# Routing, norm and last result cut into shorter chains, and each expert's tokens taken as three groups, then four

## What was changed

The layer norm's chain has 11 links instead of 14, by multiplying twice in one instruction. The sigmoid of the first 30 batches moves into the end of the attention stage, and routing does it for the last two alone. The first tries are constants copied ahead of the transposed scores. ScalarE makes 10 of the 32 one-hot rows of expert 0's list instead of 8. The `b1` load moves into routing; expert 0's gates are computed after its row numbers, at the start of the experts stage, and its gathers read the row numbers directly, ahead of the copies. Each expert's chunks have three and four groups instead of four and three. The last group of the last expert adds its low product and its scaled bias apart, and one VectorE instruction then scales and finishes it instead of two VectorE instructions and one of ScalarE.

```diff
                 p, yb = b % 2, y[:].bitcast(I32)
-                dve.wait_ge(ln, 14 * b + k + 1)
+                dve.wait_ge(ln, 11 * b + k + 1)
                 elif k == 1:
-                    ins = dve.tensor_scalar(var[:], mv[:, 1:2], EPS, None, ALU.add)
+                    ins = dve.tensor_scalar(nvh[:], mv[:, 1:2], EPS, -0.5, ALU.add, ALU.mult)
                 elif k == 2:
-                    ins = dve.tensor_scalar(yb, var[:].bitcast(I32), 1, None, ALU.logical_shift_right)
+                    ins = dve.tensor_scalar(yb, nvh[:].bitcast(I32), 0x7FFFFFFF, 1, ALU.bitwise_and, ALU.logical_shift_right)
                 elif k == 3:
-                    ins = dve.tensor_scalar(yb, yb, -1.0, float(0x5f3759df), ALU.mult, ALU.add)
-                elif k == 13:
+                    ins = dve.tensor_scalar(yb, yb, -1.0, float(0x5f3759df - (1 << 22)), ALU.mult, ALU.add)
+                elif k == 10:
                     ins = dve.tensor_scalar(x2[p][:], x1[p][:], mv[:, 0:1], y[:], ALU.subtract, ALU.mult)
-                elif k % 3 == 1:
-                    ins = dve.tensor_tensor(yy[:], y[:], y[:], ALU.mult)
-                elif k % 3 == 2:
-                    ins = dve.scalar_tensor_tensor(yy[:], yy[:], -0.5, var[:], ALU.mult, ALU.mult)
+                elif k % 2 == 0:
+                    ins = dve.tensor_scalar(yy[:], y[:], y[:], nvh[:], ALU.mult, ALU.mult)
                 else:
                     ins = dve.scalar_tensor_tensor(y[:], yy[:], 1.5, y[:], ALU.add, ALU.mult)
-                ins.then_inc(x2_ready if k == 13 else ln, 1)
+                ins.then_inc(x2_ready if k == 10 else ln, 1)
...
+                if m == B:
+                    dve.wait_ge(ahead, 2)
+                    dve.reciprocal(of_batches(T.S[:], 0, AHEAD), of_batches(T.en[:], 0, AHEAD)).then_inc(ahead, 1)
+                    dve.wait_ge(ahead, 3)
+                    src, dst = split_in_two(T.S[:], T.Sr[:], 0, AHEAD)
+                    for h in range(2):
+                        dve.tensor_scalar(dst[:, h], src[:, h], 2.0 ** 64, 2.0 ** -62, ALU.mult, ALU.max)
...
+                if m == B - 1:
+                    dve.wait_ge(lg_copied, AHEAD)
+                    dve.tensor_scalar(of_batches(T.en[:], 0, AHEAD), logits_of(T.lg[:], 0, AHEAD), -87.0, None, ALU.max)\
+                       .then_inc(ahead, 1)
+                    dve.wait_ge(ahead, 1)
+                    dve.wait_ge(far_exp, 1)
+                    dve.tensor_scalar(of_batches(T.en[:], 0, AHEAD), of_batches(T.en[:], 0, AHEAD), 1.0, None, ALU.add)\
+                       .then_inc(ahead, 1)
...
     link(7, dve.tensor_copy(T.rt[:].rearrange("p c g -> p (c g)"), pR[:, 0:5 * NG]))
     wait(dve, T.idx_ready, at(2, 0))
     link(8, dve.scalar_tensor_tensor(T.idx[:], T.rt[:, 0, :], float(LQ), T.rt[:, 4, :], ALU.mult, ALU.add))
+    if gates:
+        list_gates(dve, T, at)
+
+
+def list_gates(dve, T, at):
+
+    def link(k, ins):
+        ins.then_inc(T.listing, 1)
+        dve.wait_ge(T.listing, at(LISTING, k))
+
     link(9, dve.tensor_tensor(T.gate[:], T.rt[:, 1, :], T.rt[:, 2, :], ALU.add))
     link(10, dve.tensor_tensor(T.gate[:], T.gate[:], T.rt[:, 3, :], ALU.add))
...
+            sp.dma_start(T.b1raw[:], b1.rearrange("e (c p) -> (e c) p", p=128)).then_inc(T.b1_loaded, 16)
+            sp.wait_ge(T.b1_loaded, 16)
             sp.wait_ge(T.w_loaded, 32)
 
...
+AHEAD = B - 2
+
+
+def of_batches(ap, b0, b1):
+    return ap.rearrange("p (e b) -> p e b", e=NE)[:, :, b0:b1]
+
+
+def logits_of(ap, b0, b1):
+    return ap.rearrange("p (b e) -> p e b", e=NE)[:, :, b0:b1]
+
+
+def split_in_two(src, dst, b0, b1):
+    return (src.rearrange("p (e q h) -> p h e q", e=NE, h=2)[:, :, :, b0 // 2:b1 // 2],
+            dst.rearrange("p (h e q) -> p h e q", h=2, e=NE)[:, :, :, b0 // 2:b1 // 2])
...
             act.wait_ge(v, 1)
-            act.activation(en[:].rearrange("p (e b) -> p e b", e=NE), en[:].rearrange("p (e b) -> p e b", e=NE), ACT.Exp, scale=-1.0)\
-               .then_inc(act_done, 1)
+            act.activation(of_batches(en[:], AHEAD, B), of_batches(en[:], AHEAD, B), ACT.Exp, scale=-1.0).then_inc(act_done, 1)
             act.wait_ge(factors_set, 14 + FINE)
             act.activation(pF[:, 0:12], factors[:].rearrange("p a b -> p (a b)"), ACT.Copy).then_inc(factors_in, 1)
...
-            for b in range(n):
-                ins = act.activation(apart[:, b], T.iota_l[:], ACT.Abs, scale=-1.0, bias=T.place_e[:, 1, 3 * n + b:3 * n + b + 1])
+            for b in range(ROWS_ACT):
+                c = B - ROWS_ACT + b
+                ins = act.activation(apart[:, b], T.iota_l[:], ACT.Abs, scale=-1.0, bias=T.place_e[:, 1, c:c + 1])
             ins.then_inc(far, 1)
             act.wait_ge(far, 1)
-            act.activation(T.L[3][:], apart[:], ACT.Relu, scale=-1.0, bias=ones[0:LQ, 0:1]).then_inc(last_rows, 1)
+            act.activation(T.L[2][:, n - (ROWS_ACT - n):n], apart[:, 0:ROWS_ACT - n], ACT.Relu, scale=-1.0, bias=ones[0:LQ, 0:1])
+            act.activation(T.L[3][:], apart[:, ROWS_ACT - n:ROWS_ACT], ACT.Relu, scale=-1.0, bias=ones[0:LQ, 0:1])\
+               .then_inc(last_rows, 1)
             act.activation(T.spot[:], pP[0:LQ, 0:EB], ACT.Copy).then_inc(T.spot_set, 1)
 
...
 
-            link(dve.tensor_scalar(en[:].rearrange("p (e b) -> p e b", e=NE), T.lg[:].rearrange("p (b e) -> p e b", e=NE),
-                                   -87.0, None, ALU.max))
+            late = of_batches(en[:], AHEAD, B)
+            link(dve.tensor_scalar(late, logits_of(T.lg[:], AHEAD, B), -87.0, None, ALU.max))
             dve.wait_ge(act_done, 1)
-            link(dve.tensor_scalar(en[:], en[:], 1.0, None, ALU.add))
-            link(dve.reciprocal(S[:], en[:]))
-
-            link(dve.tensor_scalar(Sr[:].rearrange("p (h c) -> p h c", h=2), S[:].rearrange("p (c h) -> p h c", h=2),
-                                   2.0 ** 64, 2.0 ** -62, ALU.mult, ALU.max))
-
+            link(dve.tensor_scalar(late, late, 1.0, None, ALU.add))
+            link(dve.reciprocal(of_batches(S[:], AHEAD, B), late))
+            src, dst = split_in_two(S[:], Sr[:], AHEAD, B)
+            link(dve.tensor_scalar(dst[:, :, :, 0], src[:, :, :, 0], 2.0 ** 64, 2.0 ** -62, ALU.mult, ALU.max))
+
+            link(dve.memset(held[0][:, 3:4], 2.0 ** -62))
+            dve.wait_ge(factors_in, 2)
+            link(dve.tensor_copy(tries, pF[:, 0:3]))
             dve.wait_ge(pe_done, 1)
             link(dve.tensor_copy(ST[:], pT[:, 0:2 * LQ]))
-
-            link(dve.memset(held[0][:, 3:4], 2.0 ** -62))
-            dve.wait_ge(factors_in, 2)
-            link(dve.tensor_scalar(tries, pF[:, 0:3], held[0][:, 3:4], None, ALU.mult))
 
             def counts():
                 for j in range(3):
...
 
-    CHUNK = [(0, 4), (4, NG)]
+    CHUNK = [(0, 3), (3, NG)]
+    N0, N1 = CHUNK[0][1], NG - CHUNK[0][1]
...
+                    def gathers(rows):
+                        for g in range(NG):
+                            pool.indirect_dma_start(out=ex[:, g, :], out_offset=None, in_=xn,
+                                                    in_offset=bass.IndirectOffsetOnAxis(ap=rows[:, g:g + 1], axis=0))\
+                                .then_inc(gathered[0 if g < CHUNK[0][1] else 1], 16)
+
+                    if not live(0):
+                        wait_alone(pool, T.listing, 8, passed)
+                        gathers(T.idx)
                     wait_alone(pool, T.listing, count(i, r, 1, LISTING, LISTING), passed)
                     pool.tensor_copy(idx[p][:], T.idx[:]).then_inc(T.idx_ready, 1)
                     pool.tensor_copy(gate[p][:], T.gate[:]).then_inc(T.idx_ready, 1)
-                    wait_alone(pool, T.idx_ready, count(i, r, 1, 2, 2), passed)
-                    wait_alone(pool, xt_ready, count(i, r, 0, 4, 4), passed)
-                    for g in range(NG):
-                        pool.indirect_dma_start(out=ex[:, g, :], out_offset=None, in_=xn,
-                                                in_offset=bass.IndirectOffsetOnAxis(ap=idx[p][:, g:g + 1], axis=0))\
-                            .then_inc(gathered[0 if g < CHUNK[0][1] else 1], 16)
+                    if live(0):
+                        wait_alone(pool, T.idx_ready, count(i, r, 1, 2, 2), passed)
+                        wait_alone(pool, xt_ready, count(i, r, 0, 4, 4), passed)
+                        gathers(idx[p])
                 if live(0):
 
                     wait_alone(pool, added, count(i, r, -1, 16 * NG, 16 * NG), passed)
                     for g in range(NG):
-                        wait_alone(pool, y_done, count(i, r, 0, NG, g + 1), passed)
+                        if not live(1) and g == NG - 1:
+                            wait_alone(pool, last_done, 1, passed)
+                        else:
+                            wait_alone(pool, y_done, count(i, r, 0, NG, g + 1), passed)
```

(120 more changed lines are left out.)

## The computation

```python
x = x + tanh(g_xattn) * xattn(layernorm(x), ctx)     # 32 batches x 112 rows x 256; 16 heads, 375 keys
xt = layernorm(x).reshape(3584, 256)
S = sigmoid(xt @ Wg).T                               # 8 experts
G, I = top_k(S, 896)                                 # each expert takes its 896 best tokens
ex = xt[I]
hid = gelu(einsum('ekh,ehf->ekf', ex, W1) + b1)      # 256 -> 1024
out = (einsum('ekf,efh->ekh', hid, W2) + b2) * G
x = x + tanh(g_ffn) * zeros.at[I].add(out)
```

## The kernel as it stood

| | before |
|---|---|
| median of three runs | 942.27 us |
| profiled execution | 937.3 us, span 935.6 us |
| granted TensorE clock, mean over the span | 0.961 |
| TensorE, VectorE, ScalarE busy | 91%, 74%, 65% |
| first instructions of routing | 531.0 us |
| first instructions of the experts stage | 580.6 us |
| first product of an expert | 592.4 us |

### One profiled run, no edit

The page is one execution under the profiler, slowest core; times in us unless marked ns, Lnnn a source line. Parts: engine busy times, 40 slices in busy tenths (PEclk is TensorE's granted clock), DMA queues, the critical chain, the costliest instruction groups (busy, mean ns, idle before and its releaser), DMA issues. The chain is left out here.

```text
span 935.6 us, 22405 instructions
## 1 busy us (share of the span) xinstructions
PE 848.9 (91%) x8448; PEld 675.5 (72%) x8448; DVE 691.4 (74%) x1926; ACT 611.7 (65%) x1312; POOL 234.0 (25%) x212
## 2 busy tenths in 40 slices
PE   5898999999999999999998402999999999999995
PEld 3555777777777777777776201888888889898884
DVE  7786888888888888888886586678676767674551
ACT  2766787787887887877866111657484857658471
POOL 5750000000000000000000241166474646554404
PEclk9999999999999999999999755999999999999998
DMA  8735566566575576575521300335436152534303
GB/s 191 189 77 132 124 164 151 131 165 144 136 168 143 136 169 144 135 169 142 121 72 42 103 8 15 128 70 134 109 73 137 45 134 50 141 88 111 34 6 40
DMA packets 96210, 104.63 MB, mean 112 GB/s; under 512 B 11744, under 2 KB 92272, under 8 KB 96112
## 3 DMA queue, kind: packets, MB, share of 16 engines
q1 hardware_dynamic: 84128, 88.50, 37.5%
q0 software_dynamic: 10752, 14.69, 9.3%
q10 hardware_dynamic: 1232, 0.12, 0.2%
HBM read 39.60 MB, written 14.68 MB: 58 GB/s over the span
## 5 line engine op out<-in xcount | busy, mean ns | idle before, releaser
L430 DVE TENSOR_REDUCE a_nm<-a_pS 112x1 f32<-112x375 f32 x512 | 268.4, 544 | 53.6 <-PE a_pS L656 50.9
L286 ACT ACTIVATE a_P<-a_pT 128x448 f32<-128x448 f32 x258 | 135.6, 546 | 43.4 <-PE a_pT L650 43.0
L656 PE MATMUL a_pS<-a_kst,a_qst 96*112 96x375 bf16 x512 | 158.4, 330 | 3.1 <-DVE a_nm L430 2.9
L1548 PE MATMUL e_p<-w2hl,e_hh 128*128 128x512 f32 x448 | 159.7, 397 | 0.0
L650 PEld LDWEIGHTS a_pT<-a_qst,a_kst 98*128 98x128 bf16 x1536 | 105.9, 98 | 57.4 <-issue 13.4
L650 PE MATMUL a_pT<-a_qst,a_kst 98*128 98x112 bf16 x1536 | 139.1, 213 | 3.2 <-issue 1.6
L1550 PE MATMUL e_p<-w2hl,e_hl 128*128 128x256 f32 x448 | 125.1, 279 | 0.0
L294 ACT ACTIVATE a_kp<-a_pK,a_bk 128x375 bf16<-128x375 f32 x180 | 103.1, 573 | 28.4 <-PE a_pK L688 28.0
L1079 POOL MEMSET r_factors<- 128x1 f32 x12 | 0.5, 103 | 468.4 <-POOLq L62 468.2
L1357 POOL DMA_INDIRECT out_dram<-e_y,e_idx x56 | 89.3, 1595 | 111.4 <-ACT e_y L1396 105.8
L1440 DVE TENSOR_TENSOR e_hl<-e_hid,e_hh 128x384 fp32r<-128x384 f32 (+1 forms) x128 | 77.8, 623 | 47.3 <-ACT e_hh L1389 46.2
(11 more groups left out here) (220 smaller groups left out, 1532.2 us busy)
## 6 DMA issues: line engine op xcount, KB each, us to landing
a_kst<-a_kp SPq DMA_DIRECT2D x192, 192.0 KB, 3.6
w<-in_L_ffn_W_dram SPq DMA_DIRECT2D x16, 1024.0 KB, 6.6
a_qst<-a_qp SPq DMA_DIRECT2D x96, 112.0 KB, 3.5
a_craw<-in_ctx_dram SPq DMA_DIRECT2D x32, 128.0 KB
a_room<-in_x_dram SPq DMA_DIRECT2D x8, 448.0 KB, 5.9
a_xb<-in_x_dram SPq DMA_DIRECT2D x32, 112.0 KB, 2.9
out_dram<-a_x SPq DMA_DIRECT2D x32, 112.0 KB, 1.9
xn_scratch<-a_x SPq DMA_DIRECT2D x32, 112.0 KB, 2.1
```

Source lines behind the costliest of these rows:

```text
L286: act.activation(P[(4 * b + quad) % 3][:, c, :], pT[u % 2][:, 0:4 * LQ], ACT.Exp).then_inc(exp_done, 1)
L430: dve.tensor_reduce(nm[:, h:h + 1], pS[h % 2][0:LQ, 0:LK], AXX, ALU.max, negate=True).then_inc(s_used, 1)
L656: pe.matmul(pS[h % 2][0:LQ, 0:LK], q_of(b, slice(0, ROWS), h), kst[b % 4][0:ROWS, h, 0:LK], start=True, stop=True).then_inc(s_ready, 1)
L1548: pe.matmul(p2[g % 2][:], hh[:, f, rows], T.w2hl[r % 2][:, f].rearrange("p q d -> p (q d)"), start=(f == 0), stop=(f == 7), skip_group_che ...
```

## On the chip

The kernel needs nearly the same time, 0.32% less.

The changed kernel takes 938.38 us, the median of 20 runs (934.63 to 941.11), against 940.61 us for the kernel before (20 runs); the ratio is 0.9968, with a 95% interval of 0.9957 to 0.9979. It is faster by 0.32%, some 3.0 us by this ratio, which is taken over all the runs (the two medians are 2.2 us apart); 6.7 us were forecast. The two profiled executions have spans of 935.6 and 934.0 us, so their traces have to account for 1.6 us.

The account below looks back on a forecast made before the run. Single chains were taken to bound the kernel where the change acts, TensorE elsewhere. Terms of 0.6 + 2.6 + 0.6 + 0.3 + 2.1 + 0.5 + 1.0 = 7.7 us, less 1 us, gave 935.6 us, between 932.5 and 939.5.

Parts of the forecast that it names:

- the last result: Last group of the last expert: one VectorE step of 0.42 us and ScalarE's 0.51 us go, together 1.0 us.
- the head start: Ahead of expert 0's first product: the terms 0.6, 2.6, 0.6, 0.3, 2.1 and 0.5 us, 6.7 us by the reflection.
- The pass over the logits: Start of routing: with only the last two batches left, pass and transpose preparation get shorter, 2.6 us saved.
- the gates moved: Between row numbers and first gather: the three gate links leave the path, an estimated 0.6 us.
- The list rows: Expert 0's list: two fewer one-hot rows give 0.3 us.
- copying, transposing and splitting the first tokens: Start of the experts stage: with three groups, split in three quarters of 1.30 us, with copy and transposes 0.5 us less.
- the `b1` load: Ahead of the filler: the load of 2.09 us is already there, counted as 2.1 us saved.
- the layer norm: Last batch before routing: three links of about 0.16 us each go, with their hand-over about 0.6 us.
- a filler ahead of the first expert: Start of the experts stage: the filler of 6.44 us, not the gathers, still sets the first product.
- expert 0, put at 1 us: First expert: its first chunk has a quarter less TensorE time to cover table load, list rows and token split; 1 us back.
- the loop: Experts after the first: they should stay bound by TensorE, with no loss booked.
- The forecast's counter-case: Seven later expert starts: TensorE waits some 1.3 us each for ScalarE to free banks; 9 us come back, time 945 us.

## Afterwards

### Why the prediction had the direction right and the size wrong

**The main cause.** The order of three groups first, then four, gives back 2 to 3 us. With four groups first again and all other parts kept, the kernel took 934.89 us, 0.9947 of the time before (0.9932 to 0.9962), where the full change has 0.9968 (0.9957 to 0.9979); these two intervals overlap a little. The order alone, put into the kernel before, made it clearly slower: 943.05 us, ratio 1.0031 (1.0018 to 1.0045). The shorter chains and the last result are thus worth about 5.0 us, and the order takes 2 to 3 us of it: in the profiles the first product starts 2.2 us earlier by it (586.49 and 588.66 us), but the first expert takes 4.4 us longer (48.92 and 44.50 us) and the later ones 0.7 us together.

**Near: the head start.** The prediction summed 6.7 us ahead of the first product; the profile has 5.95 (592.44 to 586.49 us). The pass over the logits gave 2.4 us of 2.6 to the first count. With the gates moved, 1.2 us and not 1.8 pass between the row numbers and the first gather, as forecast. The list rows gave 0.2 of 0.3, copying, transposing and splitting the first tokens 0.4 of 0.5, and the `b1` load left the path.

**Too high: the layer norm.** Three links fewer were put at 0.6 us. The merged links take 0.27 us where the single ones took 0.16, so 0.2 us are saved, and an output projection at a lower granted clock (2.05 us, before 1.12) ate that: in the two profiles routing began no earlier. Single profiles can't settle so small a term. In four profiles of kernels with the changed kernel's code up to the first product, routing starts at 531.26, 531.42, 533.38 and 534.09 us; in the last two the granted clock is also at its lower level for 6.8 us earlier in the attention stage (from 512.1 and from 75.5 us). From routing's start to the first product all four take 55.2 us, where 61.4 passed before.

**Missed: who sets the first product.** The products that TensorE runs as a filler ahead of the first expert were expected to set its start still. These 15 products took 5.29 us instead of 6.44, at a mean granted clock of 0.67 instead of 0.54, and the third gather, landed at 583.9 us, 0.1 us after their end, set the transposes.

**The step that failed: expert 0, put at 1 us, cost 4.4.** Between the first products of experts 0 and 1 the changed kernel takes 48.92 us and the kernel before 44.48. Only 0.8 us go where the prediction saw them: the shorter first chunk is through while ScalarE is still behind its 1.28 us function table load. The Trainium skill, page "ScalarE: Activation LUTs", section "What ACT_TABLE_LOAD costs", gives about 1283 ns for such a load; the trace agrees. With the order alone these 0.8 us stand by themselves (22.16 us from first product to first group, 21.37 before). The other 3.6 us were in no term: they are completion signals of TensorE that come late. ScalarE gets the first product's 0.9 us after its rows end, where 0.1 us passed before, and the chain to the first group is 0.8 us longer by it (22.98 us). VectorE gets the third group's 2.8 us late, and its chain of 14.6 us from there to expert 1 moves back with it. The third group's delay appears in the profiles of all five kernels with three groups first (2.8 us in three, 1.4 us in two) and in neither with four; the first product's appears in the four of these five that have the shorter chains too, and not with the order alone. Moving TensorE's wait for the second chunk's hidden values a group earlier, or holding expert 0's output transfers back, halves the third group's delay (47.52 and 47.55 us for expert 0); with the transfers held the time was 934.55 us, a gain that the halved delay alone does not explain. What delays the signals stays open.

**Also missed: the loop.** The other experts were to stay bound by TensorE. Five of them pay about 0.15 us each, as the eight products of 384 columns take 8.48 us when they come first and 8.32 when they come second; 0.73 us are gone by expert 7. The forecast's counter-case, in which TensorE waits 1.3 us for ScalarE's banks at each of seven starts, did not come: only one of the five shows a stall where the first bank is used again, of 0.1 us. Why the products are slower in the others stays open.

**The last result** was put at 1.0 us and gave 0.8: the last transfer leaves 1.58 us earlier in the profile, 0.78 of it the head start that is left. With the old ending put back the kernel took 938.17 us, ratio 0.9976, which agrees, though its interval (0.9965 to 0.9988) overlaps the full change's. So the profile's sum is 5.95 - 4.44 - 0.73 + 0.80 = 1.58 us, against 1.6 us between the spans.

The time of 938.38 us lies in the range of 932.5 to 939.5, but the gain of 0.32% is within the half per cent that was given 0.24, not beyond it, which was given 0.71. That the time lies in the range is in part luck: the range was worked out from 942.27 us, the median of three runs, and over 20 runs the kernel before has a median of 940.61 us, so that less than half of the gain forecast was enough.

### What to carry to other kernels

A start that is moved forward is worth what the next stage keeps of it: follow the first unit of work to its end, with the waits that now come in another order, before the head start is booked. When a change has a reordering beside cuts, time the reordering alone; here it was the main part that cost, and the kernel without it gained 5.0 us and not 3.0. A smaller first portion starts sooner, but the fixed costs of the engines behind it then lie over less work (here 0.8 us by the table load). And where the start of a stage moves by up to 2.8 us between executions of the same code, as here, read what a change does to a stage from the stage's own first instruction: there the four profiles agree within 0.1 us.

### What the runs showed of the hardware that was not expected

- TensorE's completion signal can reach the engine that waits for it long after the last matmul row of the group: 2.8 us in three profiles and 1.4 us in two, for the third group of expert 0. With TensorE's wait moved a group earlier, the second group's signal is late too, by 0.6 us. The first product of expert 0 shows the same on a smaller scale: its six matmuls end at about 587.8 us by the rows, and ScalarE's table load, which waits for them, starts at 588.68; in four profiles this gap is 0.9 us, in the other three 0.1 us.
- A VectorE instruction on 112 single values takes 0.27 us with two per-partition scalars from memory, where the links whose scalars are constants took 0.15 to 0.16; with one such scalar, an instruction on 128 single values took 0.22 us.
- The granted clock falls to its lower level, 1.2 GHz, at different points in nearly equal code: over 520 to 524 us it is 1.00 in the trace before and 0.56 after. From 500 to 520 us TensorE was busy for 17.1 us in the trace before and for 16.2 us in the one after. One group of four matmuls takes 2.05 us instead of 1.12 at the lower level.
